# Routing steps packed two to a place on VectorE, ranks one turn and sends two turns sooner, in a two-layer decoder kernel

**Profile.** One profiled execution on the slowest core, in us unless ns is written; L12 is line 12 of the kernel. 1 busy time (PEld: TensorE's weight loads), 2 busy tenths in 40 slices (PEclk: granted clock), 3 DMA queues, 4 the chain that ended last, 5 costly groups with the idle time before them and its releaser, 6 DMA issues.

```text
span 3355.9 us, 96086 instructions
## 1 busy us (share of the span) xinstructions
PE 2634.5 (79%) x34821; PEld 2172.9 (65%) x35010; DVE 1663.9 (50%) x4865; ACT 1426.7 (43%) x4418; POOL 1832.6 (55%) x2203
## 2 busy tenths in 40 slices
PE   4899999989889899989989898621676666777664
PEld 2677777777777777777777776521666666666663
DVE  3355666556556556556565564440223444444444
ACT  1345554554545455454545454300333333334332
POOL 2233335666566566666566564565555555555554
PEclk9999999999999999999999998755888888888887
DMA  8111112222222222222222111127445555555553
GB/s 235 44 44 48 49 49 76 65 82 78 71 82 63 82 63 83 67 81 80 66 82 63 58 38 40 58 81 213 121 126 157 165 174 168 171 167 175 160 170 121
DMA packets 345904, 336.81 MB, mean 100 GB/s; under 512 B 106679, under 2 KB 311055, under 8 KB 345104
## 3 DMA queue, kind: packets, MB, share of 16 engines
q1 hardware_dynamic: 302440, 225.72, 23.4%
q0 software_dynamic: 43008, 104.93, 8.9%
HBM read 137.58 MB, written 192.94 MB: 98 GB/s over the span
## 4 chain that ended last, share of the span: by engine, by line
PE 66%; another core or an unknown queue 11%; issue 10%; ACT 6%; POOL 4%; DVE 2%; DMA 1%; DVEq 0%; SPq 0%; ACTq 0%; POOLq 0%
PE wide L589 9%; PE small L637 6%; PE small L642 5%; PE wide L575 4%; PE wide L565 4%; PE wide L569 3%; POOL xs_d L1197 3%; PE wide L852 3%; PE small L852 2%; PE small L832 2%; PE small L505 2%; PE small L495 2%; PE wide L583 2%; PE small L652 2%
## 5 line engine op out<-in xcount | busy, mean ns | idle before, releaser
L1232 POOL DMA_INDIRECT ys_d<-y,dest x576 | 559.4, 971 | 451.8 <-ACT y L1091 298.4
L1197 POOL DMA_INDIRECT xs_d<-rows,idx x512 | 531.6, 1038 | 115.6 <-issue 115.5
L832 PE MATMUL small<-consts,hid 128*88 128x128 f32 x576 | 137.0, 327 | 257.7 <-ACT hid_t L1085 233.8
L832 PEld LDWEIGHTS small<-consts,hid 128*88 128x88 f32 x576 | 74.3, 147 | 279.4 <-issue 260.3
L1350 DVE TENSOR_REDUCE mx_b<-wide 128x8 f32<-128x960 f32 x128 | 148.2, 1158 | 204.2 <-PE wide L575 204.1
L1741 DVE SCALAR_TENSOR_TENSOR hid<-act_g,tok,small 128x88 f32<-128x88 f32 x288 | 75.4, 303 | 298.6 <-ACT act_g L1098 173.5
L1350 DVE TENSOR_REDUCE mx_h<-wide 128x8 f32<-128x960 f32 x128 | 148.2, 1158 | 145.2 <-PE wide L575 145.2
L945 ACT ACTIVATE pt_h<-wide 120x1024 f32<-120x1024 f32 x128 | 132.1, 1032 | 196.5 <-PE wide L589 196.5
L1350 DVE TENSOR_REDUCE mx_a<-wide 128x8 f32<-128x1024 f32 x128 | 156.7, 1224 | 108.5 <-PE wide L575 103.4
L1741 DVE SCALAR_TENSOR_TENSOR hid<-act_g,tok,wide 128x88 f32<-128x88 f32 x288 | 75.5, 303 | 256.3 <-ACT act_g L1098 104.7
L945 ACT ACTIVATE pt_b<-wide 120x1024 f32<-120x1024 f32 x128 | 131.6, 1028 | 152.1 <-PE wide L589 152.1
(11 more groups left out here) (348 smaller groups left out, 8257.0 us busy)
## 6 DMA issues: line engine op xcount, KB each, us to landing
tok<-xs_d SPq DMA_DIRECT2D x288, 256.0 KB
xs_d<-zeros SPq DMA_DIRECT2D x72, 768.0 KB
got<-ys_d SPq DMA_DIRECT2D x64, 512.0 KB
xs_d<-nowhere SPq DMA_DIRECT2D x72, 256.0 KB
ys_d<-y,dest POOLq DMA_INDIRECT x576
xs_d<-rows,idx POOLq DMA_INDIRECT x512
w_gu<-wgu_d SPq DMA_DIRECT2D x1, 5632.0 KB
x_in<-x_d SPq DMA_DIRECT2D x64, 64.0 KB
```

What stands on the lines that cost most here:

```text
L832: mm = pe.transpose(HT[0:I, i * P:(i + 1) * P], hid[:, j % R_H, i, :], ident)
L1197: nc.gpsimd.indirect_dma_start(out=xs_d, out_offset=bass.IndirectOffsetOnAxis(ap=idx[:, b % 2, q, j:j + 1], axis=0), in_=rows[:, b % 4, q, ...
L1232: nc.gpsimd.indirect_dma_start(out=y_rows, out_offset=bass.IndirectOffsetOnAxis(ap=dest[:, t % R_D, i, :], axis=0), in_=y[:, t % R_Y, i, : ...
```

**Timings so far.**

- median of 3 runs: 3383.19 us
- profiled execution: 3357.73 us, its span 3355.9 us
- PE busy: 2634.5 us (79%)
- PEld busy: 2172.9 us (65%)
- DVE busy: 1663.9 us (50%)
- ACT busy: 1426.7 us (43%)
- POOL busy: 1832.6 us (55%)
- chain that ended last, by engine: PE 66%; another core or an unknown queue 11%; issue 10%; ACT 6%; POOL 4%; DVE 2%

**Reference program.**

```python
x = x + L0_attn(layernorm(x))               # causal self-attention with rope          (stage letter a)
x = x + L0_xattn(layernorm(x), ctx, mask)   # attention to the context                 (b)
x = x + L0_ffn(layernorm(x))                # x @ sign(weight).T                       (f)
x = x + L1_attn(layernorm(x))               # FAVOR+ features, 32 a head               (g)
x = x + L1_xattn(layernorm(x), ctx, ctx)    # attention to the context, no mask        (h)
x = x + L1_ffn(layernorm(x))                # mixture of experts                       (r)

def L1_ffn(x):      # E = 64 experts in 8 groups, TOP_K = 8, inner width 88
    scores = sigmoid(x @ gate_w.T); choice = scores + gate_bias
    # a group's score: sum of its two best; the best 4 groups stay; the best 8 experts of those are taken
    w = 2.5 * scores_of_taken / (sum(scores_of_taken) + 1e-20)
    routed = sum over taken e of w[e] * (silu(x @ Wg[e].T) * (x @ Wu[e].T)) @ Wd[e].T
    return routed + shared_mlp(x)
```

**Modification.** The generator's steps are untouched; more of them are called in each place of VectorE's loop: 36 calls a turn in place of 18. The ranks move from turn n - 15 to n - 14, the sends from n - 18 to n - 16, and the loop has 81 turns in place of 83. One flag of a matmul's accumulation differs besides: `start` is set for the first of four matmuls into a bank where it was set for each of them.

```diff
--- before
+++ after
@@ -34,7 +34,7 @@
 ROUTED = 2.5
 GONE = -3.0e38
 VP = H * M + 24
-DEPTH = 19
+DEPTH = 17
 
 CONSTS = [("ident", P), ("causal", P), ("causal_t", P), ("upper", P), ("rope_c", 2 * P), ("rope_s", 2 * P),
           ("blocks", H * DA), ("first_slot", E), ("last_tile", E), ("tile_no", TCOLS), ("expert", E), ("before", NG * NG)]
@@ -581,7 +581,7 @@
                         if by_key:
                             rows_c = slice(M * c, M * c + M)
                             pe.matmul(wide[0:sk_t, c, i * P:(i + 1) * P], sel[rows_c, i, 0:sk_t], mx_t[j][rows_c, r % 2, :],
-                                      start=mask_t is None, stop=False, skip_group_check=True)
+                                      start=mask_t is None and i == 0, stop=False, skip_group_check=True)
                 for i in range(4):
                     for c in strips_t:
                         if by_key:
@@ -750,13 +750,13 @@
 
             for n in range(TICKS):
                 ctx_keys_values("d", 2, n - 6, 3, ("h_rs", n - 9))
-                if (n - 15) % GR == 0:
-                    ranks((n - 15) // GR, 1, ("r_e", n - 10))
+                if (n - 14) % GR == 0:
+                    ranks((n - 14) // GR, 1, ("r_e", n - 10))
                 scores("b", n - 2, "a", n - 1, 0, ("g_sub", n - 5), ("g_sub", n - 5))
                 favor_turn(n - 5, 2, ("g_ot", n - 6))
                 project("g", "o_f", n - 6, 0, ("c_ve", n - 1))
                 weighted("b", "c_ve", n - 3, 3, ("d_ve", n - 6))
-                free_of_ranks((n - 15) // GR)
+                free_of_ranks((n - 14) // GR)
                 turn("g", n - 4, 1, ("r_e", n - 10))
                 scores("b", n - 2, "a", n - 1, 1, ("a_e1", n - 1), ("b_mx0", n - 2))
                 favor_qkv(n - 4, 2, ("g_qte", n - 5))
@@ -1199,31 +1199,31 @@
                     in_=rows[:, b % 4, q, :], in_offset=None).then_inc(sent[b % 4], 16)
 
             for n in range(TICKS):
-                send(n - 18, 0)
+                send(n - 16, 0)
                 normalise("g", n - 4)
                 own_keys("h", "d", "d_ke", n - 6)
                 own_keys("b", "c", "c_ke", n - 1)
-                send(n - 18, 1)
+                send(n - 16, 1)
                 normalise("a", n)
-                send(n - 18, 2)
+                send(n - 16, 2)
                 normalise("r", n - 9)
                 max_high("b", n - 2)
                 max_low("b", n - 2)
-                send(n - 18, 3)
+                send(n - 16, 3)
                 normalise("h", n - 6)
                 rope_sum(n)
                 own_keys("a", "a", "a_ra", n)
                 favor_eps(n - 5)
                 normalise("f", n - 3)
-                send(n - 18, 4)
+                send(n - 16, 4)
                 normalise("b", n - 1)
-                send(n - 18, 5)
+                send(n - 16, 5)
                 max_high("a", n)
                 max_high("h", n - 7)
                 max_low("h", n - 7)
                 max_low("a", n)
-                send(n - 18, 6)
-                send(n - 18, 7)
+                send(n - 16, 6)
+                send(n - 16, 7)
             pool.wait_ge(table_in, 32)
             for t in range(NP):
                 pool.wait_ge(dest_made, KEPT + t + 1)
@@ -1635,13 +1635,14 @@
                 state[b] = "after"
 
             for n in range(TICKS):
-                if (n - 15) % GR == 0:
-                    choose((n - 15) // GR)
+                if (n - 14) % GR == 0:
+                    choose((n - 14) // GR)
                 heads_out("g", n - 6)
                 route(n - 13)
+                route(n - 13)
                 moments("a", n)
-                if (n - 15) % GR == 0:
-                    ranks_out((n - 15) // GR, 1)
+                if (n - 14) % GR == 0:
+                    ranks_out((n - 14) // GR, 1)
                 moments("r", n - 9)
                 mean_var("a", n)
                 maxima("b", 0, n - 2)
```

**Effect.** Run time went up by 1.9%.

The changed kernel takes 3440.51 us (median of 10 runs, 3425.63 to 3454.88) against 3376.68 us (10 runs, 3364.07 to 3391.91) before: 1.019 times, 95% interval [1.0164, 1.0217]. It is slower, by some 64 us.

What follows compares the result with a forecast made beforehand. The prediction took TensorE to set the pace in the first stage. Late reduces cost 22 us and the stage's end gained 12, so +10 us on 3383; it predicted 3391 us, 8 in 10 between 3356 and 3418.

Steps and rivals of the forecast that it cites:

- The waits, 2.2 us a group of four turns: Stage one, second reduce of mx_b: 1.0 us late in one turn, 1.2 in the ranks' turn, straight into TensorE.
- TensorE's later waits probably absorb some; I count 22 us: Stage one: TensorE's later waits for ScalarE absorb some of the reduces' lateness, leaving 22 us of 33 at most.
- bound of 33 us: Stage one: 2.2 us of lateness in each group of four turns, 15 groups, 33 us at most.
- The end of stage one, 12 us gained: Stage one's tail: sends end 20 us sooner; only some 12 us reach TensorE's first expert matmul, expert weights keeping the queue full.
- The sum: Whole kernel: 22 us of waits less 12 us gained at the stage's end, +10 us on 3383.

Runs made afterwards that it cites:

- the six steps moved: Changed kernel, six routing steps moved from between mx_b's reduces: four ahead of mx_h's second reduce, two behind mx_a's; 3386.6 us, 1.0131 times the kernel before.

**Why the prediction was wrong.**

The forecast was 3391 us with a range of 3356 to 3418, a change within 1%; it is 3440.51 us and 1.9% slower. The cause that it named for the loss, late reduces that hold up TensorE, is the right one; it was sized at less than a third, and what the clock adds to it was not in the sum.

**Main cause.** VectorE's reduces of the scores free the banks that TensorE writes next. Two routing steps in each place, where there was one, put them late, TensorE stands still until they end, and more of its matmuls run at the lower clock, 1.2 GHz. In 44 turns of stage one TensorE's idle time rose from 135.2 to 173.9 us, 28.2 of the 38.7 us ahead of the scores of h, and its busy time from 1297.2 to 1338.3 us with the same matmuls. The packing alone, without the sooner ranks and sends, took 1.0182 times the kernel before (in its turns TensorE's waits ahead of the scores of h were 35.2 us, 6.6 in the kernel before), and six useless products ahead of the second reduce of mx_b took 1.021 times it. With the old 18 calls in the turn of the ranks alone, the loss fell from 1.9% to 1.1%.

**The waits, 2.2 us a group of four turns: nearly right at one place, and others left out.** The prediction counted steps against VectorE's idle time ahead of one reduce, and got 1.0 and 1.2 us for the two turns. Measured at that place is 1.11 and 1.46 us more, 2.6 a group. It left out the reduces of mx_a, which also lost their idle time; waits of TensorE ahead of the transposes of the maxima of h and ahead of the queries of b grew by 8.7 us in 44 turns, 0.8 a group. In all TensorE's idle time grew by 3.5 us a group. That the mx_a reduces cause these is argued: the code has GpSimd wait for both of them before it makes the maxima of h, on which that transpose and ScalarE's copy of it hang.

**"TensorE's later waits probably absorb some; I count 22 us": failed.** The prediction cut its own bound of 33 us by a third. Next to nothing was absorbed. With six useless products ahead of the reduce the waits at the scores of h grew by 34.2 us in 44 turns (3.1 a group), TensorE's whole idle time by 32.5 us against the kernel before as profiled on another chip, and the kernel lost 69 us. The likely reason, which no run isolates: the waits that TensorE has later in a turn come from the same chain (maxima, GpSimd, ScalarE), which starts late as well.

**The clock: missing from the sum.** It was put at nothing, and in the pair of traces it is 41.1 of the 79.8 us. The trace of before already had it: turns of about 31.4 us at a mean clock of 1.00 and 33 to 34 us at 0.95. After, a wait of 1.77 us was followed by 3.4 us at 0.50, and one of 3.02 us by some 6.8 us. The clock fell 37 times in 44 turns, 24 before, and 19 of these falls lasted 6.8 us, two before. The time at the lower level went from 87 to 192 us, and each of those 105 us cost about 0.39 us of length (41.1/105), since TensorE is busy for most of them. The size differs from one execution to the next: the kernel before, profiled once more on another chip, had 118 us at the lower level and nine falls of 6.8 us, and against that trace the clock's part is some 32 us of 76.3; with the packing alone it is 7.2 of 37.5. That the clock is lower not only in the profiled pair is shown by the timed runs: on one chip the mean clock granted was 0.892 to 0.899 in the kernel before (7 runs), 0.883 to 0.891 with the packing alone (4 runs) and 0.882 to 0.893 with the six products (4 runs). The Trainium skill, in "TensorE: Matmul & The Clock Gate", section "A second HAM failure mode: psum-queue depth-cycling", describes a kernel in which the PE "micro-idles between MM groups frequently enough" for its clock to swing between the two rates; the trace here agrees in kind, with waits of up to 3.1 us between groups of matmuls and 37 falls in 44 turns.

**The end of stage one, 12 us gained: nearly right.** The last send came 20.7 us sooner against the end of stage one's matmuls (20 forecast), and the first expert matmul 15.6 us. The rest was lost behind the last send: SyncE began the loads of stage two 19.5 us behind its end, 5.8 us before, and the first expert matmul followed them after 3.9 us, 12.5 us before. The prediction laid this on the expert weights, which are asked for behind the tables; the order of the transfers fits, and no run shows it. With the packing but the old sends, the gap was 103.6 us, as before.

**The sum.** With the measured terms of the profiled pair: 100.0 in stage one - 15.6 + 7.4 = 91.8 us. The medians differ by 64 us; with the same 15.6 us gained, a usual run loses about 80 us in stage one, some 5 us a group, against the 1.5 us a group forecast. The waits are 3.5 us of that by the pair of traces, which leaves 1.5 us or so for the clock by my estimate. The accumulation flag that the change also touches plays no part: its eight matmuls on mx_t_h take 0.43 us in the trace before and 0.43 with the flag changed, at the same clock, and the packing without it was as slow.

**What stays open.** No run removed the clock's falls with the waits left in, so their share is read from the traces, not shown by a run of its own, and it lies anywhere between a fifth and a half of the loss in the turns. The packing alone lost less than the changed kernel if the gain between the stages is set aside, 1.8% against about 2.4%; what the sooner ranks and sends add is not settled. Nor is it shown that some place takes the steps for nothing: ahead of the second reduce of mx_h four moved steps, or four products, held up TensorE too (waits of 2.03 and 1.17 us where 0.43 is usual).

**What to carry to other kernels.**

An engine that is busy half of the time may have no room where it matters: this VectorE had 0.96 us ahead of a reduce on which TensorE starts 0.1 to 0.2 us later, and side work is to be sized place by place against that, at the load of the fullest turn. Bunching the same work into fewer turns cost time here though the average was the same. Where TensorE sets the pace, count a wait put into it at more than its length: with the clock it cost 1.2 to 2.1 times the added idle time in the traces of this case. Idle time that an engine shows ahead of an operation is not slack if the one that waits for that operation starts at once when it ends; look at the waiter.

**What the runs showed of the hardware.**

The granted clock fell behind waits of TensorE much shorter than a whole turn: 1.77 us, then 3.4 us at 0.50; 3.02 us, then about 6.8 us. In the kernel before no wait of the 44 turns was longer than 2.4 us, and the clock fell 24 times. The falls in these turns lasted 3.4 or 6.8 us, in all traces, and they began in two places of the turn: about 16 to 20 us behind the rope product, around the wait ahead of the queries, in all kernels (up to 23 us with the six steps moved), and 29 to 35 us behind it where the scores of h were held up, in the changed kernel, the packing alone and the run with six products, but not in the kernel before. With four steps moved ahead of the second reduce of mx_h, or four products put there, some began 5 to 7 us behind the rope product, where the new wait was. Most waits were not followed by one: in the changed kernel four of 22 at the scores of h were, and with the old 18 calls in the turn of the ranks, waits of 1.18 us on average stayed there and no fall began behind them.

How many falls last 6.8 us differs between executions of the same kernel: two of 24 in one trace of the kernel before, nine of 26 in another.

Four VectorE products of 128x256 took 2.82 us in one place of the turn and six took 2.85 us in another, 0.70 against 0.48 us each. The traces don't name what slows them.
